# Layer 0's score bias and mask carried in the folded key matrix, with the preparation's PSUM copies on ScalarE and new issue orders

**Trace summary.** How to read it: one execution, slowest core, us unless ns; L and a number is a source line. 1 busy time by engine, 2 the same in 40 slices (tenths; PEclk the granted TensorE clock), 3 DMA queues, 4 the chain that set the end, 5 groups by cost and what they waited for, 6 DMA issues and landing times.

```text
span 475.9 us, 7629 instructions
## 1 busy us (share of the span) xinstructions
PE 416.5 (88%) x2708; PEld 314.6 (66%) x2708; DVE 324.7 (68%) x753; ACT 269.5 (57%) x638; POOL 241.9 (51%) x328
## 2 busy tenths in 40 slices
PE   5999688678787777988798898899999999999996
PEld 4686485324675653766564565677888787888885
DVE  4798898999979889847979867667984544330000
ACT  3227241155554456786732588787465587776664
POOL 5203203220053567797240269988685445567685
PEclk9979977699998999999995999999999999999999
DMA  8800000090000000000000000000000000000000
GB/s 295 290 2 1 1 2 0 19 334 13 1 2 0 1 1 0 1 2 1 0 1 1 0 2 2 0 1 1 1 2 0 1 1 0 24 2 0 1 1 23
DMA packets 7829, 12.30 MB, mean 26 GB/s; under 512 B 640, under 2 KB 6208, under 8 KB 7664
## 3 DMA queue, kind: packets, MB, share of 16 engines
q1 hardware_dynamic: 7696, 11.75, 7.4%
q0 software_dynamic: 96, 0.07, 0.1%
HBM read 11.29 MB, written 0.52 MB: 25 GB/s over the span
## 4 chain that ended last, share of the span: by engine, by line
PE 54%; DVE 23%; POOL 12%; ACT 6%; issue 3%; DMA 1%; POOLq 0%; DVEq 0%; ACTq 0%
PE ps L1581 16%; PE ps L1594 8%; POOL prod L485 5%; DVE mx L946 3%; PE ps L1399 3%; PE ps L1338 3%; POOL prod L490 2%; PE ps L1536 2%; PE ps L1386 2%; DVE prod L1139 2%; DVE MV L954 2%; ACT MV L526 2%; PE ps L1236 1%; POOL MV L495 1%; DVE XH L934 1%
## 5 line engine op out<-in xcount | busy, mean ns | idle before, releaser
L1581 PE MATMUL ps<-XT,gu_sb 128*128 128x256 f32 (+1 forms) x384 | 92.1, 383 | 0.8 <-ACT MV L526 0.7
L512 POOL TENSOR_TENSOR MV<-MV 128x256 f32<-128x256 f32 (+1 forms) x96 | 71.7, 761 | 36.0 <-ACT MV L526 35.2
L526 ACT ACTIVATE MV<-ps 128x256 f32<-128x256 f32 (+5 forms) x146 | 71.6, 499 | 26.7 <-PE ps L1243 6.7
L1581 PEld LDWEIGHTS ps<-XT,gu_sb 128*128 128x128 f32 (+1 forms) x384 | 65.5, 181 | 17.5 <-ACT MV L526 3.3
L418 POOL TENSOR_SCALAR ve<-mv 128x2 f32<-128x2 f32 x32 | 7.2, 224 | 118.7 <-DVE mv L926 110.9
L711 ACT ACTIVATE MV<-ps 128x256 f32<-128x256 f32 (+1 forms) x96 | 37.1, 386 | 30.5 <-PE ps L1581 28.7
L1594 PEld LDWEIGHTS ps<-dn_sb,MV 128*128 128x128 f32 (+1 forms) x384 | 46.6, 191 | 2.6 <-POOL MV L512 0.5
L1594 PE MATMUL ps<-dn_sb,MV 128*128 128x128 f32 (+1 forms) x384 | 47.7, 276 | 0.3 <-POOL MV L512 0.3
L485 POOL TENSOR_TENSOR prod<-XG,wv 128x1280 f32<-128x1280 f32 x16 | 37.9, 2370 | 15.9 <-DVE wv L1112 15.3
L946 DVE TENSOR_REDUCE mx<-ps 128x16 f32<-128x1024 f32 x24 | 29.2, 1218 | 12.9 <-PE ps L1615 9.9
L934 DVE TENSOR_SCALAR XH<-xall,mv,rs 128x128 f32<-128x128 f32 x64 | 24.1, 419 | 15.5 <-POOL rs L419 15.4
(11 more groups left out here) (271 smaller groups left out, 925.2 us busy)
## 6 DMA issues: line engine op xcount, KB each, us to landing
gu_sb<-in_gateup SPq DMA_DIRECT2D x1, 2816.0 KB, 9.6
gu_sb<-in_wa SPq DMA_DIRECT2D x3, 512.0 KB, 7.9
dn_sb<-in_down SPq DMA_DIRECT2D x2, 512.0 KB, 11.9
we_sb<-in_we SPq DMA_DIRECT2D x1, 716.0 KB, 12.2
gu_sb<-in_wa SPq DMA_DIRECT2D x1, 640.0 KB, 4.3
wc_sb<-in_wc SPq DMA_DIRECT2D x1, 640.0 KB, 10.1
rows_sb<-in_rows SPq DMA_DIRECT2D x1, 576.0 KB, 7.6
xall<-in_x SPq DMA_DIRECT2D x1, 512.0 KB, 6.3
```

The costliest lines, as they stand in the source:

```text
L512: pool.tensor_tensor(w.HT[u % 6][0:m, :], w.HT[u % 6][0:m, :], w.SG[u % 2][0:m, :], ALU.mult).then_inc(*pool_out.mark(n, "h"))
L526: return act.activation(out_ap, in_ap, ACT.Copy)
L1581: mm = pe.matmul(slot_bank(n, "up", u)[0:m, 256 * k:256 * k + 256], gu_sb[:, k, e * I3 + i0:e * I3 + i0 + m], batches[n].XT[:, :, :].rearr ...
```

**Starting point.**

| what | value |
|---|---|
| time, median of 2 runs (range) | 479.72 us (476.92 to 482.52) |
| profiled execution: its time / its span | 478.08 us / 475.9 us |
| TensorE matmul (PE) busy | 416.5 us, 88% |
| VectorE (DVE) busy | 324.7 us, 68% |
| ScalarE (ACT) busy | 269.5 us, 57% |
| GpSimd (POOL) busy | 241.9 us, 51% |
| first key products (L1236) / first M0 products (L1248) / first scores (L1386) start | 5.08 / 10.95 / 18.74 us |
| last start of a preparation product (L1300) on the chain that ended last | 78.88 us |
| chain that ended last, by engine | PE 54%, DVE 23%, POOL 12%, ACT 6% |

**Task.**

```python
x = x + _L0_xattn_ref(_layernorm(x, axis=-1), ctx_1024, ctx_1024, mask_BxS2_bk0, ...)

def _L0_xattn_ref(q, k, v, att_mask, Wq, bq, Wk, bk, Wv, bv, Wo, bo):
    # 16 heads of 64
    q_h = (q @ Wq.T + bq).reshape(bz, len_q, 16, 64).transpose(0, 2, 1, 3)
    k_h = (k @ Wk.T + bk).reshape(bz, len_k, 16, 64).transpose(0, 2, 1, 3)
    v_h = (v @ Wv.T + bv).reshape(bz, len_k, 16, 64).transpose(0, 2, 1, 3)
    scores = jnp.einsum('bhqd,bhkd->bhqk', q_h, k_h) / jnp.sqrt(jnp.float32(64))
    scores = jnp.where(att_mask[:, None, None, :], jnp.float32(-1000000000.0), scores)
    attn = jax.nn.softmax(scores, axis=-1)
    out = jnp.einsum('bhqk,bhkd->bhqd', attn, v_h)
    return out.transpose(0, 2, 1, 3).reshape(bz, len_q, 1024) @ Wo.T + bo
```

**Patch.** Normalized features sum to zero, so feature 127 is minus the sum of the others. The change subtracts column 127 of Wq from the other 127 columns (GpSimd, one 128x8x127 operation), puts bq in its place, and sets feature 127 of the normalized x to one. So the last row of M0 comes out as the key times bq; the mask is added to that row by a bf16 product of one row ahead of the M0 products. Jobs b0 and b0T, their VectorE chain and the bias product behind each pair of scores are gone. ScalarE alone now reads the M0, V0 and VO jobs (V0 in two reads of 64 partitions, one each half); VectorE keeps its half of the K0 jobs and the small jobs of layers 1 and 3. The zeroing of the bf16 parts is gone, and GpSimd sets some small constants instead. The issue orders of all four engines are new.

```diff
 ORDER = {
-    "pool": ("0302P3P211P001000111130210303201132202001030000000110110111121132132310023112P1332323323230222231320"
...
+    "pool": ("200211PP3300P010101113021033200121320200103000000001101111121113123120301231213232232323203232321200"
...
...
         dn_sb = sb("dn_sb", [P, E3, len(CHUNKS), D])
         ident_bf = sb("ident_bf", [P, P], BF16)
         ones_bf = sb("ones_bf", [P, P], BF16)
+        last_row = sb("last_row", [1, P], BF16)
         w1q = sb("w1q", [P, FF], BF16)
         w2q = sb("w2q", [P, FF // P, D], BF16)
         wfc = sb("wfc", [P, FF])
...
 
         MV = sb("MV", [P, 2, B, NC8 * P])
         M0, VO0 = (MV[:, k, :, :].rearrange("p b (c k) -> p b c k", c=NC8) for k in range(2))
-        bias0 = sb("bias0", [P, NC8 * P], BF16)
         KT = [None, sb("KT1", [P, B, CTX]), sb("KT3", [P, B, CTX])]
         Kbd = [None, sb("Kbd1", [P, 8, CTX]), sb("Kbd3", [P, 8, CTX])]
         Vbd = [None, sb("Vbd1", [P, B, NC8, 32]), sb("Vbd3", [P, B, NC8, 32])]
...
         wsc = sb("wsc", [P, 4])
         filler = sb("filler", [P, 8])
         spare = slots[1].KF[:, :, :].rearrange("p a b -> p (a b)")
-        bpart = prod[:, 2048:2560].bitcast(BF16).rearrange("p (b c r) -> p b c r", b=B, c=NC8)
-        bres = spare[:, 0:64].rearrange("p (r k) -> p r k", r=2)
         m0w = spare[0:1, 64:128].bitcast(I32)
         m0row = spare[0:1, 128:384].bitcast(BF16).rearrange("p (b q k) -> p b q k", b=B, q=2)
         m1i = spare[:, 384:512].bitcast(I32).rearrange("p (t k) -> p t k", t=TILES)
...
 
         memsets = sem("memsets")
         mrows = sem("mrows")
+        wq_ready = sem("wq_ready")
+        halves = sem("halves")
         prep_mm = sem("prep_mm")
         prep_act = sem("prep_act")
         prep_dve = sem("prep_dve")
...
         kbd3_ready = sem("kbd3_ready")
 
         JOBS = ([("K0", c, "ad", c) for c in range(NC8)]
-                + [("M0a", 0, "d", 2), ("M0a", 1, "a", 3), ("b0", 0, "d", 4)]
-                + [("M0", c, "da"[c % 2], 5 + c) for c in range(2)]
-                + [("b0T", 0, "a", 7), ("b0T", 1, "a", 4)]
-                + [("M0", c, "da"[c % 2], 4 + (c - 1) % 4) for c in range(2, NC8)]
-                + [("b0", 1, "d", 7)]
-                + [("V0", c, "ad", 4 + c % 4) for c in range(NC8)]
-                + [("b0T", 2, "a", 4), ("b0T", 3, "a", 5), ("VOa", 0, "d", 6), ("VOa", 1, "a", 7)]
-                + [("VO", c, "da"[c % 2], 4 + c % 4) for c in range(NC8)]
-                + [("K1", 0, "d", 4), ("V1", 0, "d", 5), ("K3", 0, "d", 6), ("V3", 0, "d", 7), ("Lfc", 0, "d", 4),
-                   ("Lpj", 0, "d", 5)])
+                + [("M0a", 0, "a", 2), ("M0a", 1, "a", 3)]
+                + [("M0", c, "a", 4 + c % 4) for c in range(NC8)]
+                + [("V0", c, "a", 4 + c % 4) for c in range(NC8)]
+                + [("VOa", 0, "a", 4), ("VOa", 1, "a", 5)]
+                + [("VO", c, "a", 4 + (c + 2) % 4) for c in range(NC8)]
+                + [("K1", 0, "d", 6), ("V1", 0, "d", 7), ("K3", 0, "d", 4), ("V3", 0, "d", 5), ("Lfc", 0, "d", 6),
+                   ("Lpj", 0, "d", 7)])
         JOB = {(k, c): n for n, (k, c, _, _) in enumerate(JOBS)}
 
         def job_bank(n):
...
             pool.memset(mhalf[:, :], -0.5).then_inc(memsets, 1)
             pool.memset(unround[:, :], -ROUND).then_inc(memsets, 1)
             pool.memset(ones_bf[:, :], 1.0).then_inc(memsets, 1)
-            pool.memset(prod[:, 2048:2560], 0.0).then_inc(memsets, 1)
+            pool.memset(last_row[0:1, 0:D - 1], 0.0).then_inc(memsets, 1)
+            pool.memset(last_row[0:1, D - 1:D], 1.0).then_inc(memsets, 1)
+            for w in batches:
+                pool.memset(w.XH[:, :, D - 1:D], 1.0).then_inc(memsets, 1)
             pool.dma_start(m1i[:, :, :], mask1.rearrange("(t p) k -> p t k", p=P)).then_inc(ld_masks, 16)
             pool.dma_start(m2i[:, :, :], mask2).then_inc(ld_masks, 16)
             for v in Vbd[1:]:
                 pool.memset(v[:, :, :, :], 0.0).then_inc(memsets, 1)
-            pool.wait_ge(memsets, 7)
+            pool.wait_ge(memsets, 11)
+            wq = part(wa_sb, WA, "Wq").rearrange("p (c d) -> p c d", d=D)
+            pool.wait_ge(ld_wq, 16)
+            pool.tensor_tensor(wq[:, :, 0:D - 1], wq[:, :, 0:D - 1], wq[:, :, D - 1:D].to_broadcast([P, NC8, D - 1]),
+                               ALU.subtract).then_inc(wq_ready, 1)
+            pool.wait_ge(wq_ready, 1)
+            pool.wait_ge(ld_cols, 16)
+            pool.tensor_scalar(wq[:, :, D - 1], part(cols_sb, COLS, "bq0"), 0.0, None, ALU.add).then_inc(wq_ready, 1)
 
             def tiny(n, part, op, after=True):
 
...
                 bank = job_bank(n)
                 if kind in ("K0", "V0"):
                     bias = "bk0" if kind == "K0" else "bv0"
-                    ins = act.activation(KVbd[0:64, c, :, 0:CTX], bank[0:64, 0:256].rearrange("p (b k) -> p b k", b=B),
-                                         ACT.Identity, bias=part(cols_sb, COLS, bias)[0:64, c:c + 1])
+                    for q in range(1 if kind == "K0" else 2):
+                        rows_q = slice(64 * q, 64 * q + 64)
+                        ins = act.activation(KVbd[rows_q, c, :, CTX * q:CTX * q + CTX],
+                                             bank[rows_q, 0:256].rearrange("p (b k) -> p b k", b=B), ACT.Identity,
+                                             bias=part(cols_sb, COLS, bias)[rows_q, c:c + 1])
+                        if kind == "V0" and q == 0:
+                            ins.then_inc(halves, 1)
                 elif kind in ("M0a", "VOa"):
                     ins = copy((M0 if kind == "M0a" else VO0)[:, 0, 4 * c:4 * c + 4, :].rearrange("p c k -> p (c k)"), bank)
                 elif kind in ("M0", "VO"):
                     ins = copy((M0 if kind == "M0" else VO0)[:, 1:B, c, :],
                                bank[:, 0:(B - 1) * P].rearrange("p (b k) -> p b k", b=B - 1))
-                else:
-                    cols512 = slice(512 * (c % 2), 512 * (c % 2) + 512)
-                    if c < 2:
-                        ins = copy(bias0[0:32, cols512], bank[0:32, :])
-                    else:
-                        copy(bias0[32:64, cols512], bank[32:64, :])
-                        ins = copy(bias0[64:128, cols512], bank[64:128, :])
                 ins.then_inc(prep_act, 1)
 
             def x_transposed(n, l):
...
                 kind, c, readers, _ = JOBS[n]
                 dve.wait_ge(prep_mm, n + 1)
                 bank = job_bank(n)
-                if kind in ("K0", "V0"):
-                    bias = "bk0" if kind == "K0" else "bv0"
+                if kind == "K0":
                     ins = dve.tensor_scalar(KVbd[64:128, c, :, CTX:P], bank[64:128, 0:256].rearrange("p (b k) -> p b k", b=B),
-                                            part(cols_sb, COLS, bias)[64:128, c:c + 1], None, ALU.add)
-                elif kind in ("M0a", "VOa"):
-                    ins = dve.tensor_copy((M0 if kind == "M0a" else VO0)[:, 0, 4 * c:4 * c + 4, :].rearrange(
-                        "p c k -> p (c k)"), bank)
-                elif kind in ("M0", "VO"):
-                    ins = dve.tensor_copy((M0 if kind == "M0" else VO0)[:, 1:B, c, :],
-                                          bank[:, 0:(B - 1) * P].rearrange("p (b k) -> p b k", b=B - 1))
-                elif kind == "b0":
-
-                    b0, b1 = (0, 1) if c == 0 else (1, B)
-                    if c == 0:
-                        dve.wait_ge(memsets, 4)
-                        count_prep(dve.tensor_copy(bpart[:, :, :, 3], bank[:, 32:36].unsqueeze(2).to_broadcast([P, B, NC8])))
-                    v = bank[:, NC8 * b0:NC8 * b1].rearrange("p (b c) -> p b c", c=NC8)
-                    r1, r2 = (bres[:, k, 0:NC8 * (b1 - b0)].rearrange("p (b c) -> p b c", c=NC8) for k in range(2))
-                    hi, mid, lo = (bpart[:, b0:b1, :, r] for r in range(3))
-                    count_prep(dve.tensor_copy(hi, v))
-                    settle_prep()
-                    count_prep(dve.tensor_tensor(r1, v, hi, ALU.subtract))
-                    settle_prep()
-                    count_prep(dve.tensor_copy(mid, r1))
-                    settle_prep()
-                    count_prep(dve.tensor_tensor(r2, r1, mid, ALU.subtract))
-                    settle_prep()
-                    ins = dve.tensor_copy(lo, r2)
+                                            part(cols_sb, COLS, "bk0")[64:128, c:c + 1], None, ALU.add)
                 elif kind == "K1":
                     ins = dve.tensor_scalar(KT1, bank[:, 0:256], part(cols_sb, COLS, "bk1"), None, ALU.add)
                 elif kind == "K3":
...
                     if n == JOB["K0", NC8 - 1]:
                         yield
                         first_mask()
-                    if (JOBS[n][0], JOBS[n][1]) == ("b0", 0):
+                    if n == JOB["K0", NC8 - 1]:
                         dve.wait_ge(ld_const, 16)
```

(69 more changed lines are left out.)

**After the run.** Slower: a run takes 2.3% more time than it did.

The kernel after took 487.4 us (median of 11 runs) beside 477.83 us of the kernel before (10 runs): ratio 1.0228, 95% interval 1.0183 to 1.0273. It is slower, by 9 to 13 us; whether by more than 2% is left open by the interval. A ratio here compares only the runs within 1.5% of the fastest of their kernel, and as single times spread widely (the kernel before: 475.34 to 483.69 us), it differs a little from what the medians give. The profiled execution took 488.2 us, its span is 486.3 us.

A forecast was written before the change was run, and what follows sets the result against it. VectorE and TensorE were taken to bound the first stage, TensorE the end. Losing 9.5 to 11 us there, 80% of 11 us less 0.5 gave about 8.5: 479.7 - 8.5 = 471.2, near 471 us, range 463 to 479.

The forecast's parts named there:

- its rival: Strongest way to slower: ScalarE's serial reads and late Wq delay VO0 and M0, new orders pair waits badly; near 490 us, chance 0.07.
- The work that goes: In the preparation beside layer 0: TensorE loses net about 9.5 us, VectorE an estimated 11 us in all.
- The one-row products: On TensorE in the preparation: nine bf16 products come in, at most 0.38 us each, 3.4 us.
- The start: Before the first M0 product: GpSimd's Wq rewrite of about 1.9 us delays 0.5 us; batch 0's scores skip the bias-row wait.
- the room: ScalarE in the preparation, busy 9.92 of 20 us from 30 to 50 us, can take over VectorE's copies.
- The lead: Earlier start from the first stage, handed through to the TensorE-bound end as far as middle stages keep it; about 8.5 us.
- 80% of the first stage's gain: Share of the first stage's 11 us, less 0.5, taken as lasting through the middle stages: about 8.5 us.

**Why the prediction was wrong.**

I had predicted 471 us, a gain of about 8.5 us; the kernel took 487.4 us (ratio 1.0228).

**The main cause.** The new GpSimd order moves the second reduction over all partitions (the scale of the 8-bit weights) behind the rms steps of batch 0, to 68 us. A reduction among ordinary GpSimd operations leaves GpSimd idle on either side, 5.8 us ahead of it and 7.0 us behind it around 0.4 us of work, each time behind two MODIFY_POOL_CONFIG, which I read as a change of GpSimd's code. At the old place these gaps fell into time in which GpSimd had nothing to do; at the new one the next layer norm needs GpSimd, VectorE waits 6.1 us for it, and the other engines run dry (TensorE busy 6.69 us of 20 from 70 to 90 us, before 14.46). Behind this wait TensorE is granted its lower clock level from 82 to 106 us; what that adds to the cost no run separates. With that one step of the order put back beside the first reduction, the kernel after took 1.0047 times the time before instead of 1.0228: 8.7 us by the ratios, 6.7 us by the medians (487.4 and 480.72 us). With that one step moved late in the kernel before, it took 1.0209 times its time, 10 us more. With plain copies in place of both reductions the kernel after took 0.9969 times the time before: the slowdown is gone. By the ratios, four fifths of it, 1.81 of 2.28 points, are this one character of the order.

**Where the prediction failed first.** Its sum had no term for the new issue orders. They stand only in its rival, together with ScalarE's reads and a late Wq: 490 us, with a chance of 0.07 for anything slower by over 2%. The time of the rival was nearly right; of its mechanism only the words that the new orders pair waits badly came true, and it named neither the engine nor the operation. The diff showed that the third P of GpSimd's order (the step of the second reduction) had moved behind "3300", and the trace before showed the two kinds of gap: 5.86 us idle ahead of the second reduction and 7.59 us behind the first, both released by "issue". I didn't put the two together.

**The work that goes was judged about right; what VectorE keeps became longer.** TensorE's busy time fell from 416.5 to 407.7 us, 8.8 us where 9.5 were estimated. The one-row products are ten and not the nine that were counted: eight into M0 took 2.7 us, and two wider ones 0.37 to 0.39 us each. VectorE's busy time fell from 324.7 to 319.3 us, 5.4 us where 11 were estimated. Yet the operations that were to go did go: half of the 64-partition reads, 3.6 us, the copies, 4.3 and 1.4 us, and the split of the bias, 2.8 us, together about 12 us. Of what stayed, the normalization operations, 64 in either kernel, took 28.7 us instead of 24.1: the mean of one rose from 419 to 491 ns. The eight of layer 0 with 127 columns account for only 4.0 us of it; more than half of the increase lies behind 200 us (14.6 instead of 11.9 us for 28 operations in either kernel). A pair that takes 0.60 us elsewhere took 2.06 us at 190.03 us, during GpSimd's multiplication of 1280 elements; that the one holds up the other was not tested.

**The start was judged nearly right.** The prediction gave the rewrite of Wq by GpSimd 1.9 us, 0.5 us of it as delay, and had the scores no longer wait for the bias rows. The rewrite took 1.89 us and was over at 10.0 us. The first M0 products began at 11.85 us instead of 10.95, 0.9 us later, and the wait ahead of them ends in the profile with VectorE's last key read and not with the rewrite. The first scores began at 15.37 us instead of 18.74.

**ScalarE did not have the room.** The prediction let ScalarE take the copies over because it had room; that was an average, 9.92 us busy of 20. But the sixteen reads of V0 come nearly in one row ahead of VO0, and in the kernel after with plain copies in place of the reductions they lead the chain of waits from 28 to 50 us with 29.6%; TensorE waits 2.0 us for them. It is seen in the trace; no run with the reads back on VectorE was made, so what it costs in time is not shown.

**The lead was not handed through.** I had taken 80% of the first stage's gain as lasting, as the end of the program is bound by TensorE (80% of 11 us less 0.5 is 8.3 or 8.4 us; the prediction has about 8.5). With plain copies in place of the reductions in both kernels, the kernel after takes 0.9969 of the time before and the kernel before 1.001. So without the late reduction the change is worth about 2 us of the 8.5, and as the intervals (0.9931 to 1.0007 and 0.9965 to 1.0054) overlap, it may be worth nothing. The 80% is the term that was mis-sized. The starts in the profiled executions show where the lead goes:

| start of | before | after, copies for reductions | lead |
|---|---|---|---|
| first load of layer 3's weights (end of the preparation) | 94.1 us | 86.0 us | 8.1 us |
| last score product of layer 0 | 117.3 us | 114.0 us | 3.3 us |
| last score product of layer 1 | 191.7 us | 191.0 us | 0.7 us |
| last product of layer 3's experts | 471.9 us | 472.2 us | -0.3 us |

The preparation really ends 8 us earlier, but the batches behind it don't: the lead is down to 3.3 us at the last score product of layer 0, and to 0.7 us at that of layer 1. These are single executions, and the granted clock differs from one to the next (0.98 and 0.95 from 130 to 200 us in these two). How much one execution can differ from another shows in the kernel before with copies for reductions, whose clock was 0.93 there: its last score product of layer 0 starts at 117.7 us, much as in the kernel before (117.3 us), but that of layer 1 at 196.2 us, 4.5 us later, with the same orders. So the loss up to layer 0's scores (8.1 to 3.3 us), where the clocks are alike (0.70 and 0.66 from 70 to 90 us, 0.96 and 1.00 from 90 to 110 us), lies in the orders and waits of that stage, while the loss from there to layer 1 (2.6 us) is smaller than that difference between two executions with the same orders. Which wait takes the first part, and how much of the second is the clock, stays open.

**What to carry to other kernels.**

When a diff changes fixed issue orders, look for the rare operation with a hidden cost on both sides, here GpSimd's reduction over partitions, and check what its engine is needed for right behind it; "issue" idle time around it in the trace before gives the price. Put such operations side by side, so that one pair of gaps serves both, or where the engine is idle anyway. Work taken off a busy engine need not show in the time: here about 12 us of VectorE's operations went from the first stage, and with the reductions out of the way the time moved by about 2 us, not clear of the noise.

**What the runs showed of the hardware.**

I had not expected that the way back costs as much as the way there: GpSimd was idle 5.8 to 5.9 us ahead of a reduction that follows ordinary operations, and 7.0 to 7.7 us behind it until the next ordinary operation (7.03, 7.25, 7.52, 7.59 and 7.65 us in four traces), where that operation did not wait for VectorE longer still. Two reductions side by side pay it once (0.93 us between them, and that for their input). A stop of GpSimd that the others wait for also costs afterwards: in the kernel after, TensorE had no product at all from 76 to 82 us and 1.19 us of them from 82 to 88 us, then the granted clock was 0.50 up to 106 us, and a score product of 512 columns took up to 1.22 us, where it takes 0.59 us at full clock. The kernel before has such a stretch too, but a shorter one (0.67, 0.50 and 0.69 in the three slices of 6 us from 76 to 94 us); with the two reductions side by side in the kernel after it was 0.54 and 0.61 from 82 to 94 us.

Nor had I expected what looks like a VectorE operation on one SBUF tensor held up by GpSimd. The kernel after, around 190 us, GpSimd's timeline and then VectorE's:

```profile
189.40 2.36 POOL L492 TENSOR_TENSOR prod<-XG,wv 128x1280 f32<-128x1280 f32 x1
```
```profile
190.03 2.06 DVE L915 TENSOR_SCALAR XH<-xall,mv,rs 128x128 f32<-128x128 f32 x2
```

The pair of normalizations ends at 192.1 us, right behind GpSimd's multiplication (191.8 us); without such a neighbour a pair takes 0.60 us (at 235.90 us). No run here isolates this, so that GpSimd is the cause is not shown.
